# The inverse transform along h of image pairs 1 to 7, moved from a stage of its own into the steps of the two layers

## The chip, the core and the metric

One core of one Trainium2 chip runs the whole program. The metric is the device time of one execution in microseconds, the median of three runs. All data is float32.

## The reference

```python
x = x + conv(_gn(x), spec_w1, spec_w2, conv_w, conv_b, k1_*, k2_*)   # x: (16, 64, 128, 128) f32; _gn: 32 groups

x_ft = jnp.fft.rfft2(x)                                   # in conv: the 16 lowest frequencies of w, 2 x 16 of h
out_ft = out_ft.at[:, :, :MODES, :MODES].set(einsum('bixy,ioxy->boxy', x_ft[:, :, :MODES, :MODES], w1))
out_ft = out_ft.at[:, :, -MODES:, :MODES].set(einsum('bixy,ioxy->boxy', x_ft[:, :, -MODES:, :MODES], w2))
x1 = jnp.fft.irfft2(out_ft, s=(h, w))
x2 = einsum('bchw,oc->bohw', x, conv_w) + conv_b
y = x1 + x2
y = kan_linear(y, k1_base, k1_spline, k1_scaler, grid)    # per pixel: silu(y) @ base.T + cubic B-splines of y,
y = kan_linear(y, k2_base, k2_spline, k2_scaler, grid)    # 8 per channel, times spline weights
return gelu(y, approximate=False)
```

## The kernel before

The program works in blocks, each with one instruction stream for each engine: `forward` (the transform of all images), `statistics_and_mix` (group norm and the product with the spectral weights, which stores the mixed modes in `modes_dram`), `inverse_rows` and `second_half`. Between two blocks all engines meet.

`inverse_rows` (L683) does the inverse transform along h. The 16 images go in 8 pairs (u is the image of the pair), in four rounds each: a round is one product for each image (L765), 64 modes by 128 rows of h by 512 columns; the two products of a round stand on the upper and the lower 64 rows of the array. Each result has a PSUM bank of its own (eight banks in all), is copied to SBUF by ACT for image 0 and by DVE for image 1 (`keep`, L768), and SP stores the pair's 2 MB to `rows_dram` (L719) and loads the modes of the pair after next (L714). At its end SP already loads the first tiles (`load_tile`, L163).

`second_half` (L790) goes over 128 tiles, 16 for each pair, of 1024 columns; a tile is 8 rows of h of both images of a pair. For a tile, PE makes y (L1025): the pointwise convolution of x, and the inverse transform along w of the tile's part of `rows_dram`. Then come layer 0 and layer 1, each 14 products of 64x64 weights (`product`, L1051): of the silu S, of `below`, of ten cubes (5 knots, two sides), of `bowl` and of `inner_cube`. ACT makes the elementwise inputs: `take` (L962) reads PSUM and makes `above` and S, `squares` (L980) makes `below`, `size`, five `offset`, `square` and `bowl`. DVE makes the cubes (L924, L940). `gelu` (L998) reads the result of layer 1; POOL then adds x to it by a DMA, and SP stores the tile.

The order is written out by hand. Step i does on PE y of tile i+2, layer 0 of tile i+1, layer 1 of tile i (L1064). ACT's step (L1005) does, for the first of these: `take` of layer 1 of tile i, `gelu` of tile i-1, `squares` of layer 1 of tile i; for the second: `take` and `squares` of layer 0 of tile i+2. Steps run from -1 to 127; the first three and the last four are written out, the others are a loop of two steps (`steps`, L849). In the loop ACT waits for PE's layer 1 ahead of the table load of `gelu`; in steps that are written out the wait stands behind that load. Results of layer 0 alternate between two PSUM buffers of two banks each (`l1_ps`, L825), so PE may write layer 0 of the next tile while ACT still has to read the one before:

```python
dst = l1_ps[like_ % 2] if layer == 0 else l2_ps
if layer == 0 and like_ >= 2:
    pe.wait_ge(S_ready[1], tile - 1)
```

Of the kernel before, what the change touches and what calls it, by code (L numbers as in the profile page):

```python
# [16 lines left out]
MODES = 16  # L17
# [74 lines left out]
def build(nc, x, w1_r, w1_i, w2_r, w2_i, conv_w, conv_b, k1_base, k1_spline, k1_scaler,  # L92
# [4 lines left out]
    with ExitStack() as keep:  # L97
# [18 lines left out]
        inverse_rows(nc, locals())  # L116
# [46 lines left out]
def load_tile(sp, t, where):  # L163

# [3 lines left out]
    rows_in = t["rows_dram"].rearrange("(p i) (t n h) (q o) -> p i t n q h o", i=2, n=2, h=HH, o=C)  # L168
    for n in range(2):
        dst = t["x_ring"][n * C:(n + 1) * C, bass.ds(slot, 1), :].rearrange("c a (i m) -> c (a i) m", i=2)  # L170
        sp.dma_start(dst, x_in[bass.ds(pair, 1), bass.ds(k, 1), n].rearrange("p t c i m -> (p t c) i m"))\
          .then_inc(t["x_loaded"], 16)
        for i in range(2):
# [509 lines left out]
def inverse_rows(nc, t):  # L683


    modes_dram, rows_dram = t["modes_dram"], t["rows_dram"]
    with ExitStack() as ctx:
        def sb(name, shape):
            return ctx.enter_context(nc.sbuf_tensor(name, shape, F32))

        def sem(name):
            return ctx.enter_context(nc.semaphore(name))

        K = 4 * MODES
        BANKS = 2 * MODES * C // MM

        inv_h_sb = sb("inv_h_sb", [2 * K, 2, H])

        spec = [sb(f"spec{p}", [2 * K, MODES * C]) for p in range(2)]
        rows = [[sb(f"rows{p}{u}", [H, 2 * MODES * C]) for u in range(2)] for p in range(2)]  # L700
        ps = [[ctx.enter_context(nc.psum_tensor(f"rows_ps{u}{k}", [H, MM], F32)) for k in range(BANKS)]
              for u in range(2)]
        inv_h_loaded = sem("inv_h_loaded")
        spec_loaded = [sem(f"spec_loaded{p}") for p in range(2)]
        rows_done = [sem(f"rows_done{u}") for u in range(2)]
        rows_kept = [sem(f"rows_kept{u}") for u in range(2)]
        rows_stored = [[sem(f"rows_stored{p}{u}") for u in range(2)] for p in range(2)]
        block = ctx.enter_context(nc.Block())

        @block.sync  # L710
        def _(sp):
            def load(pair, p):
                for u in range(2):
                    sp.dma_start(spec[p][u * K:(u + 1) * K, :],  # L714
                                 modes_dram[:, :, :, bass.ds(2 * pair + u, 1)].rearrange("s r h b l f -> (s r h) (b l f)"))\
                      .then_inc(spec_loaded[p], 16)

            def store(pair, p, u):
                sp.dma_start(rows_dram[bass.ds(2 * pair + u, 1)].rearrange("a h f -> (a h) f"),  # L719
                             rows[p][u][:]).then_inc(rows_stored[p][u], 16)  # L720

            for u in range(2):
                sp.dma_start(inv_h_sb[u * K:(u + 1) * K], t["inv_h"]).then_inc(inv_h_loaded, 16)
            load(0, 0)
            load(1, 1)
            with sp.Fori(0, PAIRS // 2 - 1) as pair2:
                for p in range(2):
                    pair = 2 * pair2 + p
                    for u in range(2):

                        sp.wait_ge(rows_kept[u], BANKS * pair + 2 * BANKS)
                        store(pair, p, u)

                    load(pair + 2, p)


            for u in range(2):
                sp.wait_ge(rows_stored[0][u], 32)
            load_tile(sp, t, place(0))
# [376 lines left out]
```

## Time and profile before

| what | value |
|---|---|
| median of 3 runs (lowest, highest) | 3775.68 us (3774.75, 3776.83) |
| the profiled execution: its own time | 3774.84 us |
| its span, first to last instruction | 3773.2 us |
| PE busy | 3665.0 us (97%) |
| DVE busy | 3529.9 us (94%) |
| ACT busy | 3390.8 us (90%) |
| chain that ended last, by engine | PE 87% |

The span is cut by stages: the blocks ahead of the inverse end at about 355 us, `inverse_rows` and the entry into `second_half` last until about 436 us, and then the 128 tiles follow. Busy shares are averages over these stages; what bounds a stage is read from its own stretch. A PE row of the timeline that stands for 8 records is one product of four matmuls (each has two records in float32). A number in square brackets behind a row is the time in which the engine stood idle before it, and what ended it.

### The profile page before, as it was taken

How to read it: one execution, taken by the hardware profiler on the slowest of the kernel's cores; microseconds unless marked ns; L12 is line 12 of the kernel's file. 1: busy time of each engine (PE TensorE's matmuls, PEld its weight loads, DVE VectorE, ACT ScalarE, POOL GpSimd, SP SyncE). 2: the span in 40 equal slices, each digit the busy share in tenths (PEclk: the TensorE clock that was granted, in tenths of full speed). 3: DMA queues.
4: the chain of work that ended last, by engine and by line, in shares of the span. 5: the costliest groups of instructions: out<-in, count | busy, mean ns of one | idle time of the engine just before them, and what ended most of it. 6: DMA issues, size and time to landing. Idle time of an engine off the chain costs nothing.

```text
span 3773.2 us, 101208 instructions
## 1 busy us (share of the span) xinstructions
PE 3665.0 (97%) x37164; PEld 2732.3 (72%) x37164; DVE 3529.9 (94%) x3916; ACT 3390.8 (90%) x3509; POOL 110.9 (3%) x132
## 2 busy tenths in 40 slices
PE   8987699999999999999999999999999999999998
PEld 4446267777777777777777777777777777777774
DVE  7764399999999999999999999999999999999996
ACT  4531499999999999999999999999999999999996
POOL 0000000000000000000000000000000000000000
PEclk9998799999999999999999999999999999999999
DMA  9998623232232233232232232232232232232232
GB/s 263 290 249 183 211 56 67 60 72 67 60 72 66 60 72 66 61 72 65 61 72 64 63 72 63 64 72 61 65 72 61 66 72 60 67 72 59 68 72 46
DMA packets 322042, 328.63 MB, mean 87 GB/s; under 512 B 86864, under 2 KB 251216, under 8 KB 319952
## 3 DMA queue, kind: packets, MB, share of 16 engines
q1 hardware_dynamic: 301008, 256.73, 25.1%
q0 software_dynamic: 18432, 67.12, 11.5%
q10 hardware_dynamic: 2560, 4.20, 0.4%
q8 instruction: 30, 0.49, 0.1%
q14 instruction: 12, 0.10, 0.0%
HBM read 239.88 MB, written 88.08 MB: 87 GB/s over the span
## 4 chain that ended last, share of the span: by engine, by line
PE 87%; DVE 0%; issue 0%; ACT 0%; POOL 0%; POOLq 0%; ACTq 0%; DVEq 0%
PE l_ps L1059 82%; PE y_ps L1046 3%; PE y_ps L1038 2%; DVE cube2l L935 0%; DVE cube3r L935 0%; ACT above L974 0%; ACT size L985 0%; ACT offset L989 0%; ACT S L978 0%; ACT below L982 0%; DVE cube1r L935 0%; DVE cube1l L935 0%; DVE cube0l L935 0%; ACT L978 0%; DVE cube0r L935 0%
## 5 line engine op out<-in xcount | busy, mean ns | idle before, releaser
L989 ACT ACTIVATE offset<-size 128x1024 f32<-128x1024 f32 x1280 | 1240.1, 1044 | 8.1
L935 DVE SCALAR_TENSOR_TENSOR cube0r<-below,offset 128x1024 f32<-128x1024 f32 x256 | 312.9, 1222 | 57.9 <-ACT offset L989 57.4
L1059 PE MATMUL l_ps<-S,turned_w 64*64 64x512 f32 x2048 | 356.9, 592 | 7.8 <-issue 7.8
L1059 PE MATMUL l_ps<-cube2r,turned_w 64*64 64x512 f32 x2048 | 356.9, 589 | 1.1 <-issue 1.1
L1059 PE MATMUL l_ps<-cube3r,turned_w 64*64 64x512 f32 x2048 | 356.8, 589 | 0.9 <-DVE cube3r L935 0.9
L1059 PE MATMUL l_ps<-cube4l,turned_w 64*64 64x512 f32 x2048 | 356.8, 589 | 0.1
L1059 PE MATMUL l_ps<-cube3l,turned_w 64*64 64x512 f32 x2048 | 356.8, 589 | 0.1
L1059 PE MATMUL l_ps<-cube4r,turned_w 64*64 64x512 f32 x2048 | 356.8, 589 | 0.1
L1059 PE MATMUL l_ps<-cube2l,turned_w 64*64 64x512 f32 x2048 | 356.8, 589 | 0.0
L1059 PE MATMUL l_ps<-cube1l,turned_w 64*64 64x512 f32 x2048 | 356.6, 589 | 0.2
L1059 PE MATMUL l_ps<-inner_cube,turned_w 64*64 64x512 f32 x2048 | 356.7, 589 | 0.0
L1059 PE MATMUL l_ps<-bowl,turned_w 64*64 64x512 f32 x2048 | 356.7, 589 | 0.0
L1059 PE MATMUL l_ps<-cube0r,turned_w 64*64 64x512 f32 x2048 | 356.0, 590 | 0.6 <-DVE cube0r L935 0.6
L1059 PE MATMUL l_ps<-cube0l,turned_w 64*64 64x512 f32 x2048 | 356.4, 589 | 0.0
L1059 PE MATMUL l_ps<-below,turned_w 64*64 64x512 f32 x2048 | 356.4, 591 | 0.0
L1059 PE MATMUL l_ps<-cube1r,turned_w 64*64 64x512 f32 x2048 | 355.9, 589 | 0.0
L935 DVE SCALAR_TENSOR_TENSOR cube4l<-above,offset 128x1024 f32<-128x1024 f32 x256 | 312.3, 1220 | 0.0
L935 DVE SCALAR_TENSOR_TENSOR cube3l<-above,offset 128x1024 f32<-128x1024 f32 x256 | 312.2, 1220 | 0.0
L944 DVE SCALAR_TENSOR_TENSOR inner_cube<-below,square 128x1024 f32<-128x1024 f32 x256 | 312.2, 1220 | 0.0
L935 DVE SCALAR_TENSOR_TENSOR cube4r<-below,offset 128x1024 f32<-128x1024 f32 x256 | 312.2, 1219 | 0.0
L935 DVE SCALAR_TENSOR_TENSOR cube3r<-below,offset 128x1024 f32<-128x1024 f32 x256 | 312.2, 1219 | 0.0
L935 DVE SCALAR_TENSOR_TENSOR cube1l<-above,offset 128x1024 f32<-128x1024 f32 x256 | 312.2, 1219 | 0.0
(121 smaller groups left out, 7761.4 us busy)
## 6 DMA issues: line engine op xcount, KB each, us to landing
big<-in_x_dram SPq DMA_DIRECT2D x128, 512.0 KB, 7.0
x_ring<-in_x_dram SPq DMA_DIRECT2D x256, 256.0 KB, 4.0
act_out<-in_x_dram POOLq DMA_DIRECT2D x128, 512.0 KB, 6.7
out_dram<-act_out SPq DMA_DIRECT2D x128, 512.0 KB, 2.7
rows_scratch<-rows SPq DMA_DIRECT2D x16, 1024.0 KB, 7.1
rows_t<-rows_scratch SPq DMA_DIRECT2D x512, 32.0 KB, 5.5
big<-in_spec_w_r_dram SPq DMA_DIRECT2D x16, 512.0 KB, 11.2
big<-in_spec_w_i_dram SPq DMA_DIRECT2D x16, 512.0 KB, 11.5
```

Source lines behind the costliest of these rows:

```text
L935: nc.vector.scalar_tensor_tensor(out=cube[q][side][:], in0=distance[layer][:], scalar=EDGE - KNOTS[q], in1=offset[layer][q][:], op0=ALU.mi ...
L944: nc.vector.scalar_tensor_tensor(out=inner_cube[:], in0=below[layer][:], scalar=EDGE, in1=square[layer][:], op0=ALU.subtract, op1=ALU.mult ...
L989: nc.scalar.activation(offset[layer][q][:], size[layer][:], ACT.Square, bias=-KNOTS[q]).then_inc(offset_ready[layer], 1)
L1038: nc.tensor.matmul(y_ps[image, n * MM:(n + 1) * MM], conv_t[par][half, image], src[half, i * MM:(i + 1) * MM], start=True, stop=False, ski ...
L1046: ins = nc.tensor.matmul(y_ps[image, at:at + W], rows[half, par, h, :], inv_w_sb[half, i, :], start=False, stop=(h == HH - 1), skip_group_ ...
L1059: ins = nc.tensor.matmul(dst[cols, r * MM:(r + 1) * MM], kan_w[layer][rows_, f, :], src[rows_, n * MM:(n + 1) * MM], start=(f == 0), stop= ...
```

## The change

`inverse_rows` is removed. Its tables, buffers and semaphores move into `second_half`. Only the four rounds of pair 0 stand in front of the first y; SP stores 16 rows of h of pair 0 first, loads tile 0 from them, then stores the other 112. The rounds of pairs 1 to 7 (n = 4 to 31) go between the products: in steps 2 to 15 PE does one round in layer 0 and one in layer 1, after the cubes of knot 1. The steps up to 17 are written out (LOOP0 goes from 2 to 18).

The rounds need PSUM: `l1_ps` becomes one buffer, and two banks (`inv_ps`, one for each image) serve all rounds from the fourth on, so a round waits until both copies of the round before are done (`rows_kept`). DVE copies behind the cubes of knot 3 of the next half step, ACT behind the `squares` of its half step. SP stores a pair's rows and loads the modes of the pair after next between the loads and stores of the tiles.

```diff
-        inverse_rows(nc, locals())
         second_half(nc, locals())
...
-        y_ps, l2_ps = ps("y_ps"), ps("l2_ps")
-        l1_ps = [ps("l1_ps0"), ps("l1_ps1")]
+        y_ps, l1_ps, l2_ps = ps("y_ps"), ps("l1_ps"), ps("l2_ps")
...
+        inv_ps = [ctx.enter_context(nc.psum_tensor(f"inv_ps{u}", [H, MM], F32)) for u in range(2)]
...
+        def inv_bank(n, u):
+            wide = (l2_ps, l1_ps, y_ps)[n - 1] if 1 <= n < BANKS else None
+            return wide[:, u * MM:(u + 1) * MM] if wide is not None else inv_ps[u][:]
+        def round_of(i, like, pos):
+            n = BANKS + 2 * (i - 2) + pos if isinstance(i, int) and i >= 2 else None
+            return n if n is not None and n < BANKS * PAIRS else None
+        def keep_round(eng, n, u, copy):
+            pair, k = n // BANKS, n % BANKS
+            if k == 0 and pair >= 2:
+                eng.wait_ge(rows_stored[pair % 2][u], 16 * (pair // 2))
+            eng.wait_ge(rows_done[u], n + 1)
+            copy(rows_out[pair % 2][u][:, k * MM:(k + 1) * MM], inv_bank(n, u)).then_inc(rows_kept[u], 1)
...
-        LOOP0, LOOP1 = 2, TILES - 4
+        LOOP0, LOOP1 = 2 + 2 * PAIRS, TILES - 4
...
+            load_spec(0)
+            for u in range(2):
+                sp.dma_start(inv_h_sb[u * K:(u + 1) * K], t["inv_h"]).then_inc(inv_h_loaded, 16)
+            load_x(sp, t, place(0))
+            load_spec(1)
+            sp.wait_ge(x_loaded, 32)
+            load_x(sp, t, place(1))
+            for u in range(2):
+                sp.wait_ge(rows_kept[u], BANKS)
+                store_rows(0, u, 0, FIRST_ROWS, first_rows_stored)
+            load_spec(2)
+            sp.wait_ge(first_rows_stored, 32)
+            load_rows(sp, t, place(0))
+            for u in range(2):
+                store_rows(0, u, FIRST_ROWS, H, rows_stored[0][u])
+            sp.wait_ge(rows_loaded, 64)
+            load_rows(sp, t, place(1))
...
# DVE's step, inside the loop over the knots q
+                        if q == 3:
+                            n = round_of(i, like, pos - 1) if pos else round_of(i - 1, like - 1, 1)
+                            if n is not None:
+                                keep_round(dve, n, 1, nc.vector.tensor_copy)
...
# ACT's step
                     if after:
                         squares(*after[:3])
+                    n = round_of(i, like, pos - 1) if pos else round_of(i - 1, like - 1, 1)
+                    if n is not None:
+                        keep_round(act, n, 0, copy)
...
# PE
+            def inverse_round(n):
+                pair, k = n // BANKS, n % BANKS
+                if k == 0:
+                    pe.wait_ge(spec_loaded[pair % 2], 32 * (pair // 2 + 1))
+                part, cols = k // (BANKS // 2), k % (BANKS // 2) * MM
+                for u in range(2):
+                    if pair > 0:
+                        pe.wait_ge(rows_kept[u], n)
+                    own = slice(u * K, (u + 1) * K)
+                    nc.tensor.matmul(inv_bank(n, u), inv_h_sb[own, part, :], spec[pair % 2][own, cols:cols + MM],
+                                     start=True, stop=True, tile_position=(u * K, 0)).then_inc(rows_done[u], 1)
...
-                    if layer == 0 and like_ >= 2:
-                        pe.wait_ge(S_ready[1], tile - 1)
+                    if layer == 0 and like_ >= 1:
+                        pe.wait_ge(S_ready[1], tile)
...
                         ins.then_inc(used[layer], 1)
+                        n = round_of(i, like, pos)
+                        if q == 1 and n is not None:
+                            inverse_round(n)
```

What the change moves stands in the order of the instructions. First PE, layer 0 of a tile, from the cubes of knot 1 on (`cube1r` and `cube1l` are its two sides), before:

```order
L1059 MATMUL l1_ps0<-cube1r,turned_w 64x512 [waits cube0_ready]
L1059 MATMUL l1_ps0<-cube1r,turned_w 64x512 x3
L1059 MATMUL l1_ps0<-cube1l,turned_w 64x512 [waits cube0_ready]
L1059 MATMUL l1_ps0<-cube1l,turned_w 64x512 x3
L1059 MATMUL l1_ps0<-cube2r,turned_w 64x512 [waits cube0_ready]
```

and with the change, in step 3 (round 6):

```order
L1061 MATMUL l1_ps<-cube1r,turned_w 64x512 [waits cube0_ready]
L1061 MATMUL l1_ps<-cube1r,turned_w 64x512 x3
L1061 MATMUL l1_ps<-cube1l,turned_w 64x512 [waits cube0_ready]
L1061 MATMUL l1_ps<-cube1l,turned_w 64x512 x3
L1076 MATMUL inv_ps0<-spec1,inv_h_sb 128x512 [waits rows_kept0]
L1076 MATMUL inv_ps1<-spec1,inv_h_sb 128x512 [waits rows_kept1]
L1061 MATMUL l1_ps<-cube2r,turned_w 64x512 [waits cube0_ready]
```

The two products of the round stand between the cubes of knots 1 and 2, each with a wait for the copies of the round before.

Second, ACT in the first part of a step that is written out, from `gelu` on, before (a part of step 1):

```order
L1003 ACTIVATE act_out<-l_ps,kan_b 128x1024 [waits used1]
L982 ACTIVATE below<-above 128x1024 [waits above1_ready]
L985 ACTIVATE size<-below 128x1024 [waits below1_ready]
L989 ACTIVATE offset<-size 128x1024 [waits size1_ready]
L989 ACTIVATE offset<-size 128x1024 x4
L991 ACTIVATE square<-size 128x1024
L995 ACTIVATE bowl<-size 128x1024 [waits used1]
L974 ACTIVATE above<-y_ps,consts 128x1024 [waits cube0_ready,consts_ready,y_done]
```

and with the change, in step 3:

```order
L996 ACT_TABLE_LOAD [waits out_stored]
L996 ACTIVATE act_out<-l_ps,kan_b 128x1024 [waits used1]
L975 ACTIVATE below<-above 128x1024 [waits above1_ready]
L978 ACTIVATE size<-below 128x1024 [waits below1_ready]
L982 ACTIVATE offset<-size 128x1024 [waits size1_ready]
L982 ACTIVATE offset<-size 128x1024 x4
L984 ACTIVATE square<-size 128x1024
L988 ACTIVATE bowl<-size 128x1024 [waits used1]
L999 ACTIVATE rows<-inv_ps 128x512 [waits rows_done0]
L967 ACTIVATE above<-y_ps,consts 128x1024 [waits cube0_ready,consts_ready,y_done]
```

The copy of image 0 (`rows<-inv_ps`), here of round 5, stands behind all of `gelu` and `squares`.

## Rows read from the trace of the kernel before

**Rows 1.** Busy time by engine, clock and DMA: the inverse stage, and steady steps.

```profile
core 0: us, PE busy (x) PEld busy (x) DVE busy (x) ACT busy (x) POOL busy (x), PEclk, DMA share, GB/s
355.00:440.00 85.00, 42.95 (x168) 17.88 (x168) 23.09 (x39) 19.11 (x32) 0.00 (x0) 0.72 0.79 264
1000.00:2000.00 1000.00, 1000.00 (x10258) 778.60 (x10254) 988.26 (x972) 980.88 (x971) 33.66 (x39) 1.00 0.29 66
```

**Rows 2.** Timeline (start us, us, what), PE: one steady step.

```profile
1990.18 0.59 PE L1059 MATMUL l_ps<-S,turned_w 64*64 64x512 f32 x1
...
2013.35 1.39 PE L1059 MATMUL l_ps<-inner_cube,turned_w 64*64 64x512 f32 x8
...
2015.94 0.59 PE L1059 MATMUL l_ps<-S,turned_w 64*64 64x512 f32 x1
...
2021.09 1.39 PE L1059 MATMUL l_ps<-cube2r,turned_w 64*64 64x512 f32 x8
```

**Rows 3.** Timeline, ACT: the same steady step.

```profile
2013.43 1.10 ACT L978 ACTIVATE S<-l_ps,kan_b 128x1024 f32<-128x1024 f32 x1
2014.86 1.28 ACT L1003 ACT_TABLE_LOAD   x1 [0.32 <-PE l_ps L1059]
...
2025.03 1.04 ACT L995 ACTIVATE bowl<-size 128x1024 f32<-128x1024 f32 x1
```

**Rows 4.** Timeline: the inverse stage up to the fourth round of pair 0.

```profile
355.33 1.14 SPq L723 DMA_DIRECT2D inv_h_sb<-inv_h_dram  x2
...
361.67 9.45 PE L765 MATMUL rows_ps<-spec,inv_h_sb 64*128 64x512 f32 x32 [12.78 <-DMA spec<-modes_scratch]
...
367.71 0.60 ACT L783 ACTIVATE rows<-rows_ps 128x512 f32<-128x512 f32 x1 [0.26 <-PE rows_ps L765]
367.76 0.69 DVE L779 COPY rows<-rows_ps 128x512 f32<-128x512 f32 x1 [0.17 <-PE rows_ps L765]
```

**Rows 5.** Timeline, PE: the first product of the second half.

```profile
436.36 1.98 PE L1038 MATMUL y_ps<-x_ring,conv_t 64*64 64x512 f32 x8 [13.10 <-DVE conv_t L921]
```

**Rows 6.** DMA issues: count, KB each, median us from issue to landing.

```profile
rows_t<-rows_scratch SPq DMA_DIRECT2D x512, 32.0 KB, 5.5
...
modes_scratch<-mixed ACTq DMA_DIRECT2D x32, 128.0 KB, 4.3
spec<-modes_scratch SPq DMA_DIRECT2D x16, 256.0 KB, 7.6
...
inv_h_sb<-inv_h_dram SPq DMA_DIRECT2D x2, 64.0 KB, 2.1
```

**Rows 7.** Timeline, PE: four rounds of one pair after a short pause.

```profile
385.69 3.70 PE L765 MATMUL rows_ps<-spec,inv_h_sb 64*128 64x512 f32 x16 [1.09 <-DMA spec<-modes_scratch]
```

**Rows 8.** Timeline, ACT: gelu in one of the last steps, written out.

```profile
3714.43 1.28 ACT L1003 ACT_TABLE_LOAD   x1
3716.12 1.11 ACT L1003 ACTIVATE act_out<-l_ps,kan_b 128x1024 f32<-128x1024 f32 x1 [0.40 <-PE l_ps L1059]
```

**Rows 9.** Timeline: ACT's end releases PE.

```profile
460.96 1.11 ACT L978 ACTIVATE S<-y_ps,consts 128x1024 f32<-128x1024 f32 x1
...
462.33 1.09 PE L1038 MATMUL y_ps<-x_ring,conv_t 64*64 64x512 f32 x8 [0.68 <-ACT S L978]
```

**Rows 10.** Timeline, PE: a pause in the statistics block.

```profile
268.82 3.92 PE L553 MATMUL mix_ps<-stats,avg_sq 128*128 128x512 f32 x4 [4.23 <-DVE dev_sq L624]
```

**Rows 11.** Windows (columns of rows 1): inside that pause, and a pause near the end.

```profile
267.00:268.00 1.00, 0.00 (x0) 0.00 (x0) 0.96 (x2) 0.00 (x0) 0.00 (x0) 0.69 1.20 208
...
3742.00:3742.50 0.50, 0.00 (x0) 0.00 (x0) 0.50 (x2) 0.50 (x2) 0.00 (x0) 0.65 0.00 0
```

**Rows 12.** Timeline, PE in the forward stage: products of two array shapes in turn.

```profile
239.41 1.94 PE L386 MATMUL along_h<-big,dft_h_sb 128*64 128x512 f32 x8
...
241.87 1.08 PE L386 MATMUL along_h<-big,dft_h_sb 128*64 128x512 f32 x4
242.88 0.66 PE L395 MATMUL planes<-eye_all,flat 128*128 128x128 f32 x4
```

**Rows 13.** Timeline: layer 1 of tile 0 on ACT, layer 0 of tile 2 on PE.

```profile
471.78 1.09 ACT L978 ACTIVATE S<-l_ps,kan_b 128x1024 f32<-128x1024 f32 x1
...
494.90 0.59 PE L1059 MATMUL l_ps<-S,turned_w 64*64 64x512 f32 x1
```

More of the change, by code:

```diff
@@ L172, in load_tile, with load_rows @@
           .then_inc(t["x_loaded"], 16)
+def load_rows(sp, t, where):
+    pair, k, slot, par = where
+    rows_in = t["rows_dram"].rearrange("(p i) (t n h) (q o) -> p i t n q h o", i=2, n=2, h=HH, o=C)
+    for n in range(2):
         for i in range(2):
@@ new lines, in _ @@
+            load_rows(sp, t, place(0))
[3 more added lines that the diff above has]
+            load_rows(sp, t, place(1))
+            AHEAD = 4
+            for j in range(2, 2 * PAIRS + AHEAD + 1):
+                if j == 2 or j % TILES_PAIR == 0:
+                    pair = j // TILES_PAIR
+                    for u in range(2):
+                        sp.wait_ge(rows_stored[pair % 2][u], 16 * (pair // 2 + 1))
@@ L888, in _ @@
                 sp.wait_ge(y_done, j)
                 load_tile(sp, t, place(j))
-            with sp.Fori(AHEAD, TILES) as j:
+                if j >= AHEAD:
+                    sp.wait_ge(x_added, 16 * (j - (AHEAD - 1)))
+                    store(place(j - AHEAD))
+                pair = (j - AHEAD - 1) // 2
+                if j % 2 == 1 and 1 <= pair < PAIRS:
+                    for u in range(2):
+                        sp.wait_ge(rows_kept[u], BANKS * (pair + 1))
+                        store_rows(pair, u, 0, H, rows_stored[pair % 2][u])
+                    if pair + 2 < PAIRS:
+                        load_spec(pair + 2)
@@ L891, in _ @@
+            for p in range(2):
+                for u in range(2):
+                    sp.wait_ge(rows_stored[p][u], 16 * (PAIRS // 2))
+            with sp.Fori(2 * PAIRS + AHEAD + 1, TILES) as j:
                 loaded, stored = place(j), place(j - AHEAD)
@@ L947, in step @@
             def step(i, like):
-                for layer, tile, like_ in work(i, like):
+                for pos, (layer, tile, like_) in enumerate(work(i, like)):
                     for q in range(NK):
@@ L1003, in gelu, with copy @@
                 nc.scalar.activation(act_out[:], l2_ps[:], ACT.Gelu, bias=kan_b[1][:, 0:1]).then_inc(gelu_ready, 1)
+            def copy(dst, src):
+                return nc.scalar.activation(dst, src, ACT.Copy)
             def step(i, like):
-                for layer, tile, like_ in work(i, like):
+                for pos, (layer, tile, like_) in enumerate(work(i, like)):
                     after = following(i, like, layer)
@@ L1016, in step @@
                     gelu(last, last)
+            for n in range(BANKS):
+                keep_round(act, n, 0, copy)
             act.wait_ge(shift_ready, 1)
@@ L1086, in step @@
                     product(dst, layer, F_CUBE, inner_cube).then_inc(used[layer], 1)
+            pe.wait_ge(inv_h_loaded, 32)
+            for n in range(BANKS):
+                inverse_round(n)
             y(0, 0, -2)
```

117 lines of the change are left out of this document (27 added, 90 removed).

## Prediction

> **What bounds the kernel now.** I read the busy time by stretch first. In a thousand microseconds of steady steps PE is busy for all 1000, DVE for 988, ACT for 981 [rows 1]: PE bounds the steps, with the two others close behind it. The stage from 355 to 440 us is another matter: PE works 43 of 85 us there, at a mean clock of 0.72, and the DMA engines are 79% busy [rows 1]; it waits for transfers.
>
> Then the timeline of one step on PE. S of layer 0 starts at 1990.18 and again at 2015.94: a step is 25.76 us. From the last product of layer 1 (`inner_cube`, 2013.35) to the place where a round would go, ahead of `cube2r` of the next layer 0 (2021.09), PE needs 7.74 us [rows 2]. A product costs (2021.09 - 2015.94) / 6 = 0.86 us.
>
> ACT in the same step waits for the end of that `inner_cube`: its table load for gelu starts at 2014.86 after 0.32 us of idling, 1.51 us behind the start of the product, and the last of `squares`, `bowl`, ends at 2025.03 + 1.04 = 2026.07 [rows 2, 3]. So ACT is tied to PE once in each step, and what stands behind `squares` comes 11.2 us after that release. The change puts ACT's copy of a round exactly there, and makes PE's next round wait for it.
>
> **The change, part by part.**
>
> *The stage in front.* Before, the stage's first DMA is issued at 355.33 [rows 4] and y of tile 0 starts at 436.36 [rows 5]. With the change the modes of pair 0 are issued ahead of the table, whose issue takes 1.14 us, so the first round starts at 361.67 - 1.14 = 360.5. The fourth copy ended at 367.76 + 0.69 on DVE, 6.8 us behind the first product [rows 4]; that gives 367.3. SP then issues two stores of 128 KB (0.57 us each, half of the 1.14 us). No row shows this store; landing took 2.1 us for 64 KB and 4.3 us for 128 KB [rows 6], and I take 3, since nothing else is queued ahead of it: 371. Four loads of rows follow, the last issued 1.7 us later, landing 5.5 us after [rows 6]: 378.2. The saving is 58 us. With 2.1 and 4.3 it is 60, with 4.3 and 7.6 us [rows 6] it is 55. The loads of tile 1 queue behind the other 112 rows; y of tile 1 is not needed until ACT comes to it one half step later, so I give them nothing.
>
> *The rounds on PE.* Four rounds took 3.70 us at full clock, about 0.86 each with the tail of the last [rows 7]. PE bounds the steps, so 28 rounds cost 28 x 0.86 = 24 us.
>
> *The new wait.* Round (step i, layer 0) waits for ACT's copy of round (step i-1, layer 1), which stands behind gelu of tile i-1 and `squares`. In steps that are written out the table load does not wait for PE: near the end it starts at 3714.43, is done at 3715.71, and only the gelu itself waits, 0.40 us [rows 8]. So the chain loses the load's 1.28 us against the loop [rows 3]: `bowl` ends 2026.07 - 1.28 - 2013.35 = 11.44 us behind the start of `inner_cube`. The copy follows; it takes 0.60 us [rows 4], some 0.1 of it while `bowl` ends: 11.94. PE starts 0.26 us after an ACT instruction that it waited for ended (460.96 + 1.11 against 462.33) [rows 9]: 12.20. PE is there after 7.74, so it stands 4.46 us. Layer 0 of the next half, layer 1 and the next gelu all stand behind it, so the loss comes back in each step: the first stall is round 5, then each layer 0 of steps 3 to 15, 14 stalls, 62 us. The round in layer 1 finds its copy about when it arrives: ACT needs some 13 us from copy to copy (`take`, `squares`), PE 0.86 + 14 x 0.86 = 12.9. I give it nothing.
>
> *The clock.* A stall of 4.46 us shows as a pause of some 3.9, since a product's record is 1.39 us against a spacing of 0.86 [rows 2]. The pause of 4.23 us [rows 10] lost the full 2.4 GHz before it ended, and near the end the clock fell to 1.2 GHz about 2 us after PE stopped [rows 11]. After such a fall eight rounds took 9.45 us [rows 4], where at full clock they take 3.70 + 3.44 = 7.14 [rows 7]: 2.3 us lost. 14 x 2.3 = 32 us; the ends are 0 (the clock holds) and 36 (2.6 each).
>
> *One buffer for layer 0.* Layer 0 of tile 1 now waits until ACT has read layer 0 of tile 0. At the start ACT does that late: S of layer 1 ends at 471.78 + 1.09 = 472.87 [rows 13], so PE starts at 473.1, and layer 0 of tile 2 follows one step later, at 498.9, against 494.90 [rows 13]: 4 us, once; with a fall of the clock 6. In the 112 steps without rounds S ends at 2013.43 + 1.10 = 2014.53 and PE needs it at 2015.94 [rows 2, 3], with 0.26 us of latency 1.15 us to spare: nothing, as long as ACT's step (25.76 less 0.32 of idling) stays the shorter one.
>
> *Shape of the array.* The rounds use 64x128 pieces of the array, the products 64x64. In the forward stage a pair of products between others of another shape takes 242.88 - 241.87 = 1.01 us, while four more records add only 1.94 - 1.08 = 0.86 [rows 12]: 0.15 us for a change of shape. Behind a stall the first change is free; 42 changes make 6 us. The ends are 0 and the whole tail of a product, 0.53 us [rows 2], 22 us. The Trainium skill speaks against the change here: the page TensorEngine Tiling (Array Packing), section Tiling Modes, says that changing the mode drains the array. By it each change would cost the whole tail, this part 22 us instead of 6, and the sum would be +86. The products of rows 12 paid less than that.
>
> *Covered.* DVE's copies: 0.69 us each [rows 4], two in a step; its step is then about 25.5 + 1.4 us, under the 32 us that the step now has on PE. If the stall were gone, PE's step of 27.5 would still cover it. The stores (2 MB for each pair) and loads of modes go into steps in which the DMA engines are 29% busy [rows 1], a step before they are needed; SP waits for ACT's copies only behind the tile's own load and store, so x, rows and results are not later than the step.
>
> **The sum.** -58 + 24 + 62 + 32 + 4 + 6 = +70 us. Against the profiled execution's own 3774.84 us that is 3845 us; it lies 0.84 below the median of 3775.68, so I forecast 3845 us, with 3825 to 3875 for this case (clock and shape terms at their ends, front by 3).
>
> **Rivals.**
> - *The stalls are there, but the clock holds.* The pause is shorter than 4.23 us, and part of it may be missed. Then the 32 us go: 3813 us. Against it: the end of the trace, where 2 us were enough after long work.
> - *Faster: the copies come in time.* If ACT's copy were done before PE reaches its round (11.94 + 0.26 us down to 7.74), stalls and clock would go: -58 + 24 + 4 + 8 = -22, 3753 us. It needs ACT 4.5 us earlier against PE; the wait for layer 1 ahead of gelu forbids it, unless one of the waits is not what it reads as.
> - *More than the sum.* The 16 steps that are now written out could run slower than the loop, or the single buffer of layer 0 could bind in all later steps: half a microsecond in each of 112 steps is 56 us, 3900 us. For it: only 1.15 us to spare; against it: the first steps are already written out and keep up.
> - *The front shrinks less than the change says*, because the small store and the loads of tile 0's rows land behind the modes of pair 2 (0.5 MB, 7.6 us apiece [rows 6], twice): some 15 us more, 3860, inside the forecast's range.
>
> **How the numbers follow.** Forecast 0.58, clock holds 0.17, faster 0.07, more than the sum 0.12, a longer front 0.06. The range reaches from the clock's case to a little above the forecast's upper end: 3808 to 3878; it leaves out the faster case and most of the last. About 0.2% (7.5 us) is what a measurement of this kernel can tell from no change: faster by more 0.06, within 0.02, slower by more 0.92.
>
> **What would show it.** In the changed profile y of tile 0 should start near 378 us; steps 3 to 15 should take 33 to 35 us, the later ones 25.76; PE should stand 3.9 us ahead of a round in each of steps 3 to 15, released by ACT's copy, with the granted clock at 1.2 GHz behind it; ACT should idle some 5 us ahead of gelu in these steps. I am wrong if PE's rounds start without a pause, if the first y comes after 390 us, or if steps behind the last round are longer than before.

## The result

The changed kernel takes 3832.5 us (median of 4 runs, 3830.0 to 3835.2), the kernel before 3775.4 in the same comparison: 1.0153 times as long, 95% interval 1.0141 to 1.0164. The forecast was 3845 us, 3808 to 3878. The profiled execution took 3830.0 us, 55.2 more than that of before.

Windows of the changed kernel (columns as in rows 1): the entry with its first tiles, the steps with rounds, and steady steps.

```profile
355.00:440.00 85.00, 58.55 (x532) 23.38 (x536) 52.78 (x58) 53.53 (x56) 1.01 (x1) 0.83 0.31 77
470.00:910.00 440.00, 390.68 (x3534) 136.18 (x3532) 351.33 (x354) 343.61 (x353) 11.24 (x13) 0.94 0.31 87
1000.00:2000.00 1000.00, 1000.00 (x10256) 695.17 (x10252) 988.13 (x971) 980.82 (x971) 33.74 (x39) 1.00 0.27 66
```

The steady steps are as before [rows 1]. In the 440 us with rounds, PE, DVE and ACT stand still for 11, 20 and 22% of the time, and the mean granted clock is 0.94. Its timeline at the front, the four places that the forecast named:

```profile
359.54 2.08 PE L1076 MATMUL inv_ps<-spec,inv_h_sb 64*128 64x512 f32 x4 [11.78 <-DMA inv_h_sb<-inv_h_dram]
...
365.95 0.84 SPq L833 DMA_DIRECT2D rows_scratch<-rows  x2
...
370.02 1.79 SPq L187 DMA_DIRECT2D rows_t<-rows_scratch  x4
...
373.26 1.99 PE L1040 MATMUL y_ps<-x_ring,conv_t 64*64 64x512 f32 x8 [7.97 <-issue]
...
438.16 1.04 PE L1061 MATMUL l_ps<-S,turned_w 64*64 64x512 f32 x8
```

The first four rows are those places; the last is the start of layer 0 of tile 2. y of tile 0 starts 63.1 us earlier than before [rows 5]; 1.1 us of it lie in the blocks ahead, which the change does not touch (the stage's first DMA is issued at 354.22, before at 355.33 [rows 4]). The waits of the changed kernel between 440 and 960 us (waited for: us in total, times, longest):

```profile
ACT act_out L996 <- PE l_ps L1061: 88.1, 15, 6.7
DVE cube2r L921 <- PE l_ps L1061: 76.4, 14, 6.4
PE inv_ps L1076 <- ACT rows L999: 50.5, 14, 3.7
```

So PE stands 14 times ahead of a round, for ACT's copy, ACT ahead of gelu, and DVE ahead of the cubes behind the round. Timeline of PE through one step, 496.54 to 530.15 = 33.61 us:

```profile
493.94 1.04 PE L1061 MATMUL l_ps<-inner_cube,turned_w 64*64 64x512 f32 x8
...
496.54 1.04 PE L1061 MATMUL l_ps<-S,turned_w 64*64 64x512 f32 x8
...
500.83 1.04 PE L1061 MATMUL l_ps<-cube1l,turned_w 64*64 64x512 f32 x8
505.51 1.13 PE L1076 MATMUL inv_ps<-spec,inv_h_sb 64*128 64x512 f32 x4 [3.64 <-ACT rows L999]
506.57 1.54 PE L1061 MATMUL l_ps<-cube2r,turned_w 64*64 64x512 f32 x8
507.87 1.95 PE L1061 MATMUL l_ps<-cube2l,turned_w 64*64 64x512 f32 x8
509.57 1.50 PE L1061 MATMUL l_ps<-cube3r,turned_w 64*64 64x512 f32 x8
...
514.32 1.04 PE L1061 MATMUL l_ps<-inner_cube,turned_w 64*64 64x512 f32 x8
...
519.47 1.04 PE L1061 MATMUL l_ps<-cube1l,turned_w 64*64 64x512 f32 x8
520.44 1.13 PE L1076 MATMUL inv_ps<-spec,inv_h_sb 64*128 64x512 f32 x4
521.50 1.09 PE L1061 MATMUL l_ps<-cube2r,turned_w 64*64 64x512 f32 x8
522.41 1.04 PE L1061 MATMUL l_ps<-cube2l,turned_w 64*64 64x512 f32 x8
...
527.56 1.04 PE L1061 MATMUL l_ps<-inner_cube,turned_w 64*64 64x512 f32 x8
530.15 1.04 PE L1061 MATMUL l_ps<-S,turned_w 64*64 64x512 f32 x8
```

And of ACT, whose copy releases the round at 505.51:

```profile
495.05 1.11 ACT L996 ACTIVATE act_out<-l_ps,kan_b 128x1024 f32<-128x1024 f32 x1 [6.67 <-PE l_ps L1061]
...
503.93 1.04 ACT L988 ACTIVATE bowl<-size 128x1024 f32<-128x1024 f32 x1
504.88 0.57 ACT L999 ACTIVATE rows<-inv_ps 128x512 f32<-128x512 f32 x1
```

Three costs can be read off. **The round:** in layer 1, where nothing waits, `cube1l` to `cube2l` takes 522.41 - 519.47 = 2.94 us, where two products take 1.72: a round costs 1.22. **The stall:** the round of layer 0 starts 4.68 us behind `cube1l`, that of layer 1 0.97 us: 3.70 us of standing. **The clock:** from the stalled round to `inner_cube` it is 8.81 us, from the other 7.12: 1.69 lost, and the windows behind each show why (PEclk is the third figure from the end):

```profile
506.00:510.00 4.00, 4.00 (x24) 1.25 (x24) 0.07 (x1) 3.94 (x5) 0.00 (x0) 0.63 0.01 2
521.00:525.00 4.00, 4.00 (x39) 1.29 (x39) 3.98 (x5) 1.08 (x1) 0.00 (x0) 1.00 0.00 0
```

The loss is not always the same, and the clock inside the pauses shows the reason. The first of these windows is the pause ahead of the round at 505.51, the second the end of the pause ahead of the next stalled round, at 539.21:

```profile
502.00:505.50 3.50, 0.00 (x0) 0.00 (x0) 2.92 (x3) 3.50 (x6) 0.00 (x0) 1.00 0.69 201
538.00:539.10 1.10, 0.00 (x0) 0.00 (x0) 0.53 (x1) 1.10 (x3) 0.00 (x0) 0.50 0.72 290
```

Where the clock was still at 2.4 GHz when the pause ended and fell only behind the round's start, 1.7 us were lost (eight cases); where it was at 1.2 GHz already before the round, more products ran slowly and 2.6 us were lost (five cases).

The same differences over all rounds give the whole account: 28 rounds x 1.22 = 34.2 us; stalls of 2.7 us once (round 5, in layer 1) and 3.70 to 3.80 us thirteen times, 51.4; behind them 1.7 us lost eight times, 2.6 five times, once nothing, 26.5; front -63.1; from y of tile 0 to layer 0 of tile 2 438.16 - 373.26 = 64.90 us in place of 58.54, +6.4. The sum is +55.4, measured +55.2. The terms are differences between stretches of the same two traces: that they add up says that no stretch is left out; what causes them is for the experiments to show.

### The profile page after: what moved, and what is told of

Its sections match the earlier page's. It is cut to its first block, busy times and chain, and to the rows that moved or that the text cites. A ratio compares the mean times of both kernels' runs of the same rounds, so it can differ in the third digit from the quotient of the medians.

```text
span 3827.8 us, 99912 instructions
## 1 busy us (share of the span) xinstructions
PE 3691.5 (96%) x37164; PEld 2336.7 (61%) x37164; DVE 3531.5 (92%) x3916; ACT 3388.9 (89%) x3509; POOL 111.1 (3%) x132
## 3 DMA queue, kind: packets, MB, share of 16 engines
q1 hardware_dynamic: 301040, 256.73, 24.5%
q8 instruction: 66, 1.08, 0.1%
## 4 chain that ended last, share of the span: by engine, by line
PE 85%; ACT 4%; issue 1%; DVE 0%; DMA 0%; SPq 0%; POOL 0%; POOLq 0%; ACTq 0%
PE l_ps L1061 79%; PE y_ps L1048 3%; ACT offset L982 2%; PE y_ps L1040 2%; PE inv_ps L1076 1%; ACT size L978 0%; ACT act_out L996 0%; ACT below L975 0%; ACT square L984 0%; ACT bowl L988 0%; ACT rows L999 0%; DMA inv_h_sb<-inv_h_dram 0%; ACT S L971 0%; ACT above L967 0%; PE l_ps L1076 0%
## 5 line engine op out<-in xcount | busy, mean ns | idle before, releaser
L921 DVE SCALAR_TENSOR_TENSOR cube2r<-below,offset 128x1024 f32<-128x1024 f32 x256 | 311.7, 1218 | 76.6 <-PE l_ps L1061 76.4
L1061 PE MATMUL l_ps<-bowl,turned_w 64*64 64x512 f32 x2048 | 343.8, 589 | 0.0
L1061 PE MATMUL l_ps<-cube0l,turned_w 64*64 64x512 f32 x2048 | 343.5, 589 | 0.0
L1061 PE MATMUL l_ps<-cube4r,turned_w 64*64 64x512 f32 x2048 | 343.4, 589 | 0.0
L1061 PE MATMUL l_ps<-cube4l,turned_w 64*64 64x512 f32 x2048 | 343.4, 589 | 0.0
L1061 PE MATMUL l_ps<-cube3l,turned_w 64*64 64x512 f32 x2048 | 343.4, 589 | 0.0
L1061 PE MATMUL l_ps<-cube1l,turned_w 64*64 64x512 f32 x2048 | 343.3, 589 | 0.0
L921 DVE SCALAR_TENSOR_TENSOR cube0l<-above,offset 128x1024 f32<-128x1024 f32 x256 | 311.6, 1217 | 0.0
L921 DVE SCALAR_TENSOR_TENSOR cube1r<-below,offset 128x1024 f32<-128x1024 f32 x256 | 311.6, 1217 | 0.0
L921 DVE SCALAR_TENSOR_TENSOR cube2l<-above,offset 128x1024 f32<-128x1024 f32 x256 | 311.5, 1217 | 0.0
```

Of the source, the lines that this page charges most:

```text
L921: nc.vector.scalar_tensor_tensor(out=cube[q][side][:], in0=distance[layer][:], scalar=EDGE - KNOTS[q], in1=offset[layer][q][:], op0=ALU.mi ...
L1061: ins = nc.tensor.matmul(dst[cols, r * MM:(r + 1) * MM], kan_w[layer][rows_, f, :], src[rows_, n * MM:(n + 1) * MM], start=(f == 0), stop= ...
```

## The experiments

In the expectations, "the kernel before" stands near 3774.5 us: in the four comparisons its median was 3773.6, 3773.6, 3774.5 and 3775.2. In the comparison of the change it was 3775.4, so differences in us between runs of two comparisons are good to some 2 us.

**Copies first.** ACT's copy goes from behind `squares` to ahead of gelu.

```diff
                         take(after[0], after[1], after[2] % 2, after[2])
+                    n = round_of(i, like, pos - 1) if pos else round_of(i - 1, like - 1, 1)
+                    if n is not None:
+                        keep_round(act, n, 0, copy)
                     if layer == 0 and like >= 1:
                         gelu(i - 1, like - 1)
...
-                    n = round_of(i, like, pos - 1) if pos else round_of(i - 1, like - 1, 1)
-                    if n is not None:
-                        keep_round(act, n, 0, copy)
```

> ACT's copy of a round moved ahead of gelu and squares in both halves of a step; nothing else. Theory (the copy's place makes the 14 stalls, and the stalls make the clock fall): in the changed kernel PE stood 51.4 us in 14 pauses (2.7 us once, 3.7 to 3.8 after that) and lost 26.5 us behind them at the lower clock. Both go, so 3832.5 - 78 = 3754.6 us, 3748 to 3762, under the kernel before (3775.4); the steps with rounds take 25.76 + 2 x 1.22 = 28.2 us, and ACT's pauses ahead of gelu shrink from 6.6 us. Rival 1 (ACT is too slow for these steps wherever its copy stands, 26.5 us of work in a step): the stall moves to another product of PE and the time stays within 15 us of 3832. Rival 2 (the stalls go, but the table load and gelu are now late and hold PE before layer 1): the steps take 29 to 31 us, 3765 to 3795 us.

Measured 3759.0 us, ratio 0.9960 (0.9947 to 0.9974): 73 us less than with the change, and faster than the kernel before. No round waits any more. Its timeline, the copy on ACT and a round of layer 0 on PE:

```profile
519.00 0.59 ACT L999 ACTIVATE rows<-inv_ps 128x512 f32<-128x512 f32 x1
519.61 1.28 ACT L996 ACT_TABLE_LOAD   x1
522.67 1.12 ACT L996 ACTIVATE act_out<-l_ps,kan_b 128x1024 f32<-128x1024 f32 x1 [1.78 <-PE l_ps L1060]
...
528.45 1.04 PE L1060 MATMUL l_ps<-cube1l,turned_w 64*64 64x512 f32 x8
529.42 1.13 PE L1075 MATMUL inv_ps<-spec,inv_h_sb 64*128 64x512 f32 x4
```

The copy ends 9.8 us ahead of the round, and ACT still waits 1.78 us for PE ahead of gelu: both rivals fall. The steps take 28.2 us, but three are longer, by 1.5, 5.7 and 1.1 us. In the middle one PE stops inside a product whose inputs are all there:

```profile
710.70 1.02 PE L1060 MATMUL l_ps<-cube0l,turned_w 64*64 64x512 f32 x5
714.66 0.84 PE L1060 MATMUL l_ps<-cube0l,turned_w 64*64 64x512 f32 x2 [2.93 <-issue]
```

From the start of layer 0 in step 1 to the start of layer 1 in step 16 this kernel needs 441.2 us, the changed one 510.7: 69.4 less, which is 77.9 (stalls and clock) less the 8.3 us of these pauses.

**Rounds of 64x64.** On top of it, the products of a round in the shape of their neighbours.

```diff
-                    nc.tensor.matmul(inv_bank(n, u), inv_h_sb[own, part, :], spec[pair % 2][own, cols:cols + MM],
-                                     start=True, stop=True, tile_position=(u * K, 0)).then_inc(rows_done[u], 1)
+                    for half in range(2):
+                        h = slice(half * C, (half + 1) * C)
+                        ins = nc.tensor.matmul(inv_bank(n, u)[h, :], inv_h_sb[own, part, h],
+                                               spec[pair % 2][own, cols:cols + MM],
+                                               start=True, stop=True, tile_position=(u * K, half * C))
+                    ins.then_inc(rows_done[u], 1)
```

> As the run with the copies first, and each round on PE is written as four products of 64x64 in place of two of 64x128, the shape that all products around it have. A round of 64x128 between two products moved them apart by 1.22 us where a product takes 0.86. Theory (the 0.36 us above a product is the change of the array's shape): a round now costs 0.86, 28 x 0.36 = 10 us less than the run with the copies first, so about 3744.5 us. Rival 1 (the 0.36 us is the wait for rows and semaphores of the round, whatever its shape): no difference, within 2 us. Rival 2 (four small products cost more than two large ones): up to 10 us more.

Measured 3748.0 us, ratio 0.9931 (0.9918 to 0.9945), 11 less than the run before. Timeline of PE around a round:

```profile
478.61 1.04 PE L1060 MATMUL l_ps<-cube1l,turned_w 64*64 64x512 f32 x8
479.47 1.04 PE L1077 MATMUL inv_ps<-spec,inv_h_sb 64*64 64x512 f32 x8
480.33 1.04 PE L1060 MATMUL l_ps<-cube2r,turned_w 64*64 64x512 f32 x8
```

0.86 us on either side: the 0.36 us were the change of shape. Steps take 27.48 us, 14 x 0.73 = 10.2 less.

**Pause filled.** The changed kernel with work for PE in the stall; `fill` is a product of layer weights with zeros, added to `dst`.

```diff
                         if q == 1 and n is not None:
+                            if pos == 0 and i >= 3:
+                                for _ in range(4):
+                                    fill(dst, layer)
                             inverse_round(n)
...
```

> The changed kernel with four further products of zeros (they add nothing to layer 0) on PE ahead of each round in layer 0 of steps 3 to 15, where it stood still for 3.7 us; four products take 3.43 us, so PE's wait for ACT's copy stays but PE works through most of it. It tells the stall from the clock. Theory (the products behind a stall are slow because the granted clock fell in the pause): the pauses shrink to 0.2 to 0.4 us, the round and the eight products behind it take 7.1 us each time instead of 8.8 to 9.8, 26.5 us go, 3806 us (3802 to 3810), and the copy ends no earlier. Rival 1 (the products behind a stall are slow because they wait for DVE or ACT, which stood still as well): they stay as slow and the time stays at 3832. Rival 2 (the work in the pause delays the release of ACT's copy too): more than 3832.

Measured 3808.1 us, ratio 1.0090 (1.0074 to 1.0105), 24 less than the change. Its timeline of PE:

```profile
505.35 3.61 PE L1073 MATMUL l_ps<-zeros,turned_w 64*64 64x512 f32 x32
509.18 1.13 PE L1086 MATMUL inv_ps<-spec,inv_h_sb 64*128 64x512 f32 x4 [0.21 <-ACT rows L1002]
...
516.29 1.04 PE L1064 MATMUL l_ps<-inner_cube,turned_w 64*64 64x512 f32 x8
```

The round starts as late as ever, but the 7.11 us behind it are those of full clock, in all 13 cases. The 2.6 us pause of round 5 was not filled, and behind it the clock fell as before (8.81 us), so 26.5 - 1.7 = 24.8 us could go; 24.5 went. The stall and the clock are two costs, and the second is the clock's, not that of late inputs.

**Copy in the middle, and round late.** Two more ways to move one end of the wait. First ACT's copy in the half step with gelu goes ahead of `square` and `bowl`; then, apart from that, PE's rounds go behind the cubes of knot 4.

```diff
                for q in range(NK):
                     nc.scalar.activation(offset[layer][q][:], size[layer][:], ACT.Square,
                                          bias=-KNOTS[q]).then_inc(offset_ready[layer], 1)
+                if n is not None:
+                    keep_round(act, n, 0, copy)
...
```

```diff
-                        if q == 1 and n is not None:
+                        if q == 4 and n is not None:
```

> The changed kernel with ACT's copy of a round in layer 1 two instructions earlier, ahead of square and bowl (2 x 0.95 us) instead of behind them; the copy of a round in layer 0 stays. Theory for the stall (it is the time by which ACT's chain ends behind PE): each of the 13 pauses of 3.7 us in layer 0 shrinks by 1.9 to 1.8 us, 25 us less; the first pause, 2.7 us in layer 1, stays. For the clock two answers are open. If it holds through a pause of 1.8 us, most of the 26.5 us behind the pauses go as well: about 3783 us. If it falls as before: 3808 us. Rival (the stall is set by something that stands before square, such as the cubes on DVE): the time stays at 3832.

> The changed kernel with PE's rounds behind the products of the fifth knot instead of the second, six products (5.15 us) later in each layer; ACT's copies stay where they are. Theory (PE stands because it comes to the round 3.7 us before ACT's copy ends): PE now comes 1.4 us after it, so no stall is left in the written-out steps and the time is that of the run with the copies first, 3759 us within 6. Rival 1 (ACT's step is too long for two copies at any place): the stall moves, over 3800 us. Rival 2 (the copy of a round in layer 0, or DVE's, now comes too late for the next round): stalls of 1 to 3 us in each layer 1, 3770 to 3800 us.

Copy in the middle: 3804.0 us, ratio 1.0073 (1.0056 to 1.0090). The waits of PE from 480 to 910 us, and the windows behind three of its pauses (1.80, 1.35 and 1.90 us long):

```profile
PE inv_ps L1077 <- ACT rows L974: 37.3, 23, 2.6
```

```profile
507.00:511.00 4.00, 4.00 (x32) 1.43 (x36) 2.16 (x3) 3.98 (x4) 0.00 (x0) 1.00 0.35 136
522.00:526.00 4.00, 4.00 (x36) 1.27 (x36) 2.62 (x4) 2.84 (x3) 0.00 (x0) 1.00 0.02 4
539.00:543.00 4.00, 4.00 (x23) 1.12 (x23) 0.69 (x1) 3.97 (x5) 0.00 (x0) 0.58 0.89 360
```

The pauses in layer 0 shrank by 1.9 us as expected, to 1.8 and 1.9. But I had not seen that layer 1 would get pauses of 1.2 to 1.4 us in their place: with PE earlier, the other copy of ACT came too late. The clock held through 21 of the 23 pauses and fell behind two of 1.8 and 1.9 us, so 3.4 us remain of the 26.5. By the trace: stalls 38.9 instead of 51.4, clock 3.4 instead of 26.5, and 4.7 for two pauses inside products; that is 31 us less over the steps.

Round late: 3764.8 us, ratio 0.9975 (0.9965 to 0.9984). No round waits; ACT's copy ends 1.5 us before PE comes to a round of layer 0 and 2.0 us before one of layer 1. Timeline of ACT, then of PE:

```profile
499.92 0.57 ACT L999 ACTIVATE rows<-inv_ps 128x512 f32<-128x512 f32 x1
```

```profile
501.98 1.13 PE L1076 MATMUL inv_ps<-spec,inv_h_sb 64*128 64x512 f32 x4
```

Three pauses inside products are left here too (2.1, 2.1 and 1.1 us), and one of 0.4 behind the last round.

**No rounds; one buffer; written out; no bursts.** Parts of the change alone. Without rounds and copies, with the stores kept (of pair 0's rows, and without SP's wait for the copies); then the kernel before with one `l1_ps`, and with steps 2 to 17 written out; then, without rounds, all stores of rows moved ahead of tile 2.

```diff
-            return n if n is not None and n < BANKS * PAIRS else None
+            return None
...
-                        sp.wait_ge(rows_kept[u], BANKS * (pair + 1))
```

```diff
-                    dst = l1_ps[like_ % 2] if layer == 0 else l2_ps
+                    dst = l1_ps if layer == 0 else l2_ps
...
-                    if layer == 0 and like_ >= 2:
-                        pe.wait_ge(S_ready[1], tile - 1)
+                    if layer == 0 and like_ >= 1:
+                        pe.wait_ge(S_ready[1], tile)
```

```diff
-        LOOP0, LOOP1 = 2, TILES - 4
+        LOOP0, LOOP1 = 18, TILES - 4
```

```diff
             load_rows(sp, t, place(1))
+            for pair in range(1, PAIRS):
+                for u in range(2):
+                    store_rows(pair, u, 0, H, rows_stored[pair % 2][u])
...
```

> The changed kernel with the rounds of pairs 1 to 7 and their copies left out; SP stores pair 0's rows in their place, so that loads, stores and the written-out steps stay (what is left out: the inverse along h of pairs 1 to 7). It times the front, the single buffer of layer 0 and the written-out steps alone. Theory: the first y comes 63 us earlier than before, the single buffer costs 6.4 us at the start and nothing later, the written-out steps take 25.76 us: 3775.4 - 57 = 3718.5 us (3715 to 3723). Rival (the written-out steps or the single buffer cost something in each step, and the rounds less than I count): 3730 to 3760.

Measured 3729.9 us, ratio 0.9884 (0.9869 to 0.9899): 13 us above 3773.6 - 57. Nearly the whole of it lies in four steps, 1.7, 6.4, 2.8 and 2.1 us longer than 25.76, each with a pause like the one above. That PE stopped there for code was a guess; of the next three runs, the last two test it.

> The kernel before, with one buffer for layer 0 in place of two, its reads and waits as in the change; nothing else. Theory (it binds once, at the start, where layer 0 of tile 1 waits 8.7 us for ACT, and the steps behind keep their 1.15 us to spare): 6.4 us more than the kernel before, 4 to 8, and the later steps stay at 25.76 us. Rival (it also binds in the steps, half a microsecond or more in each of 124): 60 us more or above.

> The kernel before, with steps 2 to 17 written out instead of run in the loop, as the change has them; nothing else. In the runs with the copies first and without rounds PE stood still 3 or 4 times for 0.4 to 2.9 us in the written-out steps, in the middle of a product, waiting for nothing that the trace shows; with the slower products behind them this made up 8 and 13 us, the part by which both runs missed what I expected. Each time one of the 16 KB packets of the instruction queue lay in a stretch in which the DMA engines were 55 to 100% busy. Theory (the pauses come from code that arrives late behind the bursts of row stores, 2 MB a pair, and of modes): without these bursts the written-out steps cost under 3 us: 0 to 3 us more than the kernel before. Rival (written-out steps pause by themselves, whatever the DMA engines do): 8 to 13 us more.

> As the run without rounds, but the 14 MB of rows that SP stores in bursts of 2 MB during steps 2 to 16 are all stored ahead of the load of tile 2, and the modes of pairs 3 to 7 are not loaded (left out: the inverse along h of pairs 1 to 7). The written-out code is the same. The first steps then wait for these stores, some 50 us at 250 GB/s, so the whole time says little; what counts is the length of the written-out steps behind them. In the run without rounds four of those steps were 1.7, 6.4, 2.8 and 2.1 us longer than 25.76 us, each with a pause in the middle of a product. Theory (code comes late behind the bursts): no such pause over 0.6 us and no such step is left, each step takes 25.7 to 25.9 us. Rival (the written-out steps pause by themselves, or because of the tile loads): three or four pauses of 1 to 3 us stay.

One buffer: 3777.8 us, ratio 1.0013 (1.0004 to 1.0022), 4 to 5 us more; the later steps stay at 25.76 us. Its wait at the start is that of the changed kernel, and y of tile 0 to layer 0 of tile 2 takes 5.2 us longer by the first of that product's records:

```profile
470.99 1.99 PE L1059 MATMUL l_ps<-S,turned_w 64*64 64x512 f32 x8 [8.68 <-issue]
```

Written out: 3774.4 us, ratio 1.0004 (0.9995 to 1.0013), which can't be told from no difference; by its trace the 16 steps cost 1.7 us more, with two pauses of 0.5 us. No bursts: 3730.0 us, and behind the early stores not one long step: all take 25.7 to 26.0 us. The windows of 500 to 900 us, of the run without rounds and of the run without bursts:

```profile
500.00:900.00 400.00, 392.89 (x3962) 247.78 (x3955) 381.30 (x376) 377.21 (x375) 12.93 (x15) 0.99 0.38 109
```

```profile
500.00:900.00 400.00, 400.00 (x4112) 313.42 (x4107) 394.27 (x387) 391.28 (x387) 13.84 (x16) 1.00 0.27 70
```

The written-out code is the same and so are the 14 MB of stores, in another place (and 2.5 MB of modes are not loaded); PE's 7.1 us of standing go, and the products at 1.2 GHz behind the longest of the four pauses. (The early stores cost as much at the start, 12.5 us between y of tile 0 and layer 0 of tile 2, so the time is the same.)

**Stores in halves, and a second buffer for tile 1.** On top of the rounds of 64x64. SP stores half of the columns of a pair's rows in each step, so each row's piece is half as long too; then, with this kept, layer 0 of tile 1 goes to the banks of the rounds.

```diff
+                        sp.wait_ge(rows_kept[u], BANKS * pair + 2 * (part + 1))
+                        store_half(pair, u, part)
...
```

```diff
-                    dst = l1_ps if layer == 0 else l2_ps
+                    dst = l2_ps if layer == 1 else inv_ps if like_ == 1 else l1_ps
...
+                    if layer == 0 and like_ == 1:
+                        pe.wait_ge(rows_kept[1], BANKS)
+                    elif layer == 0 and like_ >= 2:
+                        pe.wait_ge(S_ready[1], tile - (like_ == 2))
...
```

> As the run with the copies first and rounds of 64x64, and the rows of a pair are stored in two halves, 1 MB in each of two steps, in place of 2 MB at once. Theory (PE's pauses without a visible wait are code that arrives late behind the bursts): shorter bursts, shorter pauses; of the 4.4 us that two pauses cost in that run's profile half goes: 2 to 4 us less, a ratio to the kernel before of 0.992 to 0.9926 where that run had 0.9931. Rival 1 (1 MB and the modes behind it are still enough to hold up a packet): the same within 0.0005. Rival 2 (SP's further waits delay the tiles): slower.

> As the run with the stores in halves, and layer 0 of tile 1, the one tile that waits for the single buffer, goes into the two banks that the rounds take up from step 2 on. Theory (that wait cost 6.4 us, once): the 8.7 us of PE's idling ahead of layer 0 of tile 1 go and 4 to 7 us with them, so about 3737 us against 3743 for the run with the halves. Rival (ACT sets the pace at the start, and PE only waits at a later product instead): under 2 us less.

Halves: 3744.5 us, ratio 0.9919 (0.9905 to 0.9932). By time this can't be told from the run with rounds of 64x64; its profile has one pause inside a product, 1.1 us, where that one had two, 1.0 and 2.1. That smaller stores help is likely by this, but not shown. With the second buffer: 3736.9 us, ratio 0.9903 (0.9888 to 0.9918), the fastest of all. Layer 0 of tile 1 now starts right behind y, at 400.10:

```profile
398.35 1.09 PE L1044 MATMUL y_ps<-x_ring,conv_t 64*64 64x512 f32 x8 [0.83 <-ACT S L976]
...
400.10 1.07 PE L1065 MATMUL inv_ps<-S,turned_w 64*64 64x512 f32 x8
```

From y of tile 0 to layer 0 of tile 2 it takes 57.9 us instead of 65.1 in the run with halves, 7.3 less, as much as the time fell (7.6).

## Why the prediction was right, step by step

The cause was right: PE's first round of a step waits for a copy that ACT has put behind gelu and `squares`, gelu waits for PE's layer 1, and the loop comes round once a step. Moving either end of the wait takes 73 us (copy earlier) or 68 us (round later) away. The time alone would not have decided it: the rival in which the clock holds (3813 us) lay inside the range as well. The clock is shown by the granted clock behind the stalls and by the filled pauses. The signs named ahead came, a little off: y of tile 0 at 373.26 (378), steps 3 to 15 of 33.6 to 34.6 us and one of 31.9, where the clock held (33 to 35), pauses of 3.6 to 3.7 us (3.9), ACT idle for 5.5 to 6.7 us ahead of gelu (some 5). The ends of 3825 and 3875 do not follow from their terms: with clock and shape at their ends and the front by 3 the sum runs from 3804 to 3868. The sizes, term by term:

| term | forecast | measured |
|---|---|---|
| front | -58 | -63.1 |
| rounds and shape of the array | 24 + 6 | 34.2 |
| stalls | 62 | 51.4 |
| clock behind them | 32 | 26.5 |
| one buffer | 4 | 6.4 |
| sum | +70 | +55.4 |

Front, stalls and clock were put 21 us too long together, the change of shape and the single buffer 7 us too short; as far as these errors cancel, the nearness of the sum is luck.

- **Front.** The store landed in about 3 us, as taken. But y started 1.4 us behind the end of the last of the four loads' issues; I had taken 5.5 us, the median of rows 6, which comes from loads with the tiles' traffic around them. The rival of a longer front fell: the modes of pair 2 were issued ahead of these loads and did not hold them up.
- **Stalls.** 3.70 us instead of 4.46. PE came to the round 7.87 us behind the start of `inner_cube` (forecast 7.74), ACT's copy ended after 11.51 (forecast 11.94), and PE started 0.06 us later (forecast 0.26). The largest part is gelu: it started 1.11 us behind the start of `inner_cube`. I had set it to the 1.51 us of the loop's table load [rows 2, 3], and in the steps with rounds a product's records span 1.04 us where the loop's span 1.39.
- **The round in layer 1.** Put at nothing, and it was nothing but once (round 5), partly by luck: where the clock had fallen, ACT's copy ended 2.2 to 3.3 us before PE came, but 0.57 us where it held. With PE earlier (copy in the middle) this wait appeared.
- **Clock.** That it falls was right, and the runs with the pause filled and the copy in the middle show it apart from the stall. The size was 1.7 or 2.6 us, by whether the clock fell behind the round's start or before it, not always 2.3, and once nothing.
- **Shape.** 0.36 us for a round's two changes, 28 x 0.36 = 10 us, where I had 6 by rows 12. The Trainium skill's page TensorEngine Tiling (Array Packing), section Tiling Modes, speaks of a drained array; I had made 22 us of that with the loop's tail of 0.53 us [rows 2]. In the steps with rounds a product's records span 1.04 us at a spacing of 0.86, a tail of 0.18 us by records whose ends are modelled, and one change cost 0.18 us: the trace does not speak against the page, it was the tail that I had taken from another stretch.
- **One buffer.** Once, at the start, and nothing in the steady steps, as forecast; 6.4 us here and 4 to 5 in the kernel before with that edit alone. The 58.54 us of the kernel before hold a pause of 1.05 us inside a product, which the changed kernel does not have; without it the term would be about 7.4 us (6.4 + 1.05, an estimate), and the run with the second buffer gave 7.3 back.
- **Covered.** DVE's copies, the stores and the loads of modes were put at nothing. In the changed kernel nothing is missing from the account, and its trace has no pause of PE without a visible wait in the steps with rounds. But once the stalls are gone, the bursts of stores cost 8 us (copies first) to 13 us (no rounds). The rival "copies in time" at 3753 us had left this out; with copies first it was 3759.

What stays open: why the clock fell early behind some pauses, late behind others and once not at all, and why the changed kernel has no pauses for code. Between 440 and 960 us 2 of its 35 packets of the instruction queue came behind 6 us in which the DMA engines were over 80% busy, with copies first 10 of 41; whether that is the whole reason no run shows.

## What to carry to other kernels

An engine that waits once a step for another must not hold, behind that wait, a copy that the other needs in the next step: place such a copy by when its input is ready and when its result is needed, not by what is convenient in the code. Work put between the products of the bounding engine should have their array shape: here it took 10 us off. And when a stall is removed, look again for what shows next: here it was 8 us of pauses behind large stores, which were gone where the stores stood elsewhere.

## What the hardware showed beyond expectation

- **Code can come late.** PE paused up to 2.9 us inside a product. The window 710 to 712 us of the run with copies first has a packet of the instruction queue among busy DMA engines (columns: queue, packets, MB, share of 16 engines):

```profile
q1 hardware_dynamic: 157, 0.50, 89.2%
q8 instruction: 1, 0.02, 4.1%
```

  Over all kept traces, between 440 us and the last tile, PE stood 23 times for 0.3 to 2.9 us inside or right behind a product whose inputs were there (three of these the profile puts down to a DVE instruction that comes after the one needed), and each time a packet of this queue had landed 1.2 to 1.7 us before PE went on. All ten pauses above 1.1 us came where the DMA engines were 83 to 100% busy in the 6 us ahead of the packet; but of such packets only some made PE stop (3 of 10 over 80% with copies first, 4 of 9 without rounds, none of 5 without bursts). Shorter pauses came on idle engines too, in the kernel before as well: its pause inside a product, and the only packet of any queue between 482 and 487 us:

```profile
486.60 0.66 PE L1059 MATMUL l_ps<-cube2r,turned_w 64*64 64x512 f32 x4 [1.05 <-issue]
```

```profile
q8 instruction: 1, 0.02, 1.3%
```

  Steps that are written out load more code (66 such packets, 30 before). That cost too little to be told by time while the DMA engines had room (ratio 1.0004), and 13 us where stores of 2 MB stood ahead of the packets (without rounds). The Trainium skill's page Runtime: NRT & Kernel Launch, section Instruction fetch mechanics, says that code is fetched in blocks of 16 KiB over a DMA queue of its own, mostly hidden. The packets are of that size (1.08 MB / 66), and without bursts the trace agrees (43 packets between 440 and 960 us, no pause); with them it was not hidden.
- **The length of a pause alone does not tell whether the clock falls.** Behind pauses of 3.7 to 3.8 us it fell 12 of 13 times, behind those of 1.8 to 1.9 us 2 of 13 times, behind those of 1.2 to 1.4 us in none of 9, and behind the 2.6 to 2.7 us of round 5 it fell in the changed kernel and in the run with the pause filled, but not in the run with the copy in the middle.
